# A four-layer graph network on eight cores: constants in two transfers, taps in three chunks, and a new order of calls

**Trace summary.** One profiled execution on the slowest core, in us unless ns is written; L12 is line 12 of the kernel. 1 busy time (PEld: TensorE's weight loads), 2 busy tenths in 40 slices (PEclk: granted clock), 3 DMA queues, 4 the chain that ended last, 5 costly groups with the idle time before them and its releaser, 6 DMA issues.

```text
span 157.0 us, 2832 instructions; the slowest of 8 cores (154.4 to 157.0 us)
## 1 busy us (share of the span) xinstructions
PE 127.6 (81%) x1077; PEld 94.9 (60%) x1077; DVE 105.1 (67%) x286; ACT 71.5 (46%) x131; POOL 53.0 (34%) x60
## 2 busy tenths in 40 slices
PE   0529789999999999798597799998898993897900
PEld 0128668865876684586596485697586573566800
DVE  0259999699184922686658847678779376529893
ACT  3127860013420128965503492491245893599400
POOL 7200039970232300214040266242235333142522
PEclk9999999999999999999789955799995799999975
DMA  5999994000000000000000000000000000000013
GB/s 139 204 263 314 323 257 130 0 4 0 0 2 0 0 4 0 0 2 0 0 4 0 0 4 0 0 2 4 2 4 0 0 0 0 4 0 4 4 32 100
DMA packets 5459, 7.10 MB, mean 45 GB/s; under 512 B 314, under 2 KB 3653, under 8 KB 5446
## 3 DMA queue, kind: packets, MB, share of 16 engines
q1 hardware_dynamic: 5446, 6.93, 15.6%
HBM read 6.40 MB, written 0.52 MB: 44 GB/s over the span
## 4 chain that ended last, share of the span: by engine, by line
PE 64%; DVE 12%; ACT 6%; DMA 5%; POOL 5%; issue 4%; SPq 1%; POOLq 0%; DVEq 0%; ACTq 0%
PE gat_ps L463 7%; PE bank_b L293 6%; PE bank_b L295 6%; PE bank_b L294 6%; DMA wf<-in_weights 5%; PE bank_c L361 5%; PE gat_ps L454 4%; PE bank_d L490 3%; PE bank_b L500 2%; ACT big L763 2%; PE bank_c L500 2%; POOL rs L877 2%; PE bank_a L432 2%; PE bank_b L432 2%; PE bank_c L432 2%
## 5 line engine op out<-in xcount | busy, mean ns | idle before, releaser
L875 POOL TENSOR_SCALAR rs<-mv 128x1 f32<-128x1 f32 (+3 forms) x14 | 6.7, 477 | 45.4 <-DVE mv L1066 45.4
L293 PE MATMUL bank_b<-rounded,w_hi 128*128 128x512 f32 x37 | 16.3, 441 | 3.9 <-DVE w_lo L955 3.9
L463 PE MATMUL gat_ps<-early,big 128*128 128x66 f16 x512 | 16.9, 194 | 0.0
L463 PEld LDWEIGHTS gat_ps<-early,big 128*128 128x128 fp8e5 x512 | 16.3, 98 | 0.9 <-issue 0.6
L869 POOL TENSOR_TENSOR big<-big 128x512 f32<-128x512 f32 x8 | 12.7, 1602 | 8.0 <-ACT big L706 8.0
L295 PE MATMUL bank_b<-rounded,w_lo 128*128 128x512 f32 x37 | 14.8, 401 | 0.0
L294 PE MATMUL bank_b<-rounded,w_hi 128*128 128x512 f32 x37 | 14.8, 401 | 0.0
L1138 DVE TENSOR_TENSOR big<-big,mask 128x512 uint32<-128x512 uint32 x16 | 12.6, 800 | 2.9 <-ACT big L763 2.9
L889 POOL TENSOR_TENSOR early<-early 128x1056 f16<-128x1056 f32 x4 | 8.8, 2192 | 8.4 <-ACT early L755 8.4
L877 POOL TENSOR_TENSOR rs<-rs,mhalf 128x1 f32<-128x1 f32 (+3 forms) x14 | 11.1, 795 | 1.2
L293 PEld LDWEIGHTS bank_b<-rounded,w_hi 128*128 128x128 f32 x37 | 7.1, 192 | 7.2 <-issue 5.9
(11 more groups left out here) (288 smaller groups left out, 298.8 us busy)
## 6 DMA issues: line engine op xcount, KB each, us to landing
big<-in_adjT SPq DMA_DIRECT2D x2, 1024.0 KB, 13.2
l_w<-in_l_w SPq DMA_DIRECT2D x2, 640.0 KB
wf<-in_weights SPq DMA_DIRECT2D x2, 576.0 KB, 10.8
early<-in_xT SPq DMA_DIRECT2D x2, 256.0 KB, 4.6
wf<-in_weights SPq DMA_DIRECT2D x1, 512.0 KB, 9.1
out<-early SPq DMA_DIRECT2D x4, 128.0 KB, 1.9
gat_w<-in_gat_w SPq DMA_DIRECT2D x1, 264.0 KB, 12.6
wf<-in_weights SPq DMA_DIRECT2D x1, 192.0 KB, 3.5
```

The lines of the kernel that those rows point to most:

```text
L293: pe.matmul(out, w(wc, 0), hi, start=first, stop=False)
L463: mm = pe.matmul(gat_ps[:, it, h * XY:(h + 1) * XY], m.s[:, h, jt, it * P:(it + 1) * P], part[:, jt, h, :], start=False, stop=(jt == NT - ...
```

**Starting point.**

| what | us |
|---|---|
| three runs: median (lowest to highest) | 159.88 (159.59 to 160.94) |
| the profiled execution, its own time | 159.32 |
| its span in the trace (slowest core) | 157.0 |
| TensorE busy (PE) | 127.6 (81%) |
| VectorE busy (DVE) | 105.1 (67%) |
| ScalarE busy (ACT) | 71.5 (46%) |
| GpSimd busy (POOL) | 53.0 (34%) |

**Task.**

```python
x = layernorm(x + gnn0(x, adj))   # 1x1 conv, 17-tap conv, exp(-distance)*adj messages, GRU
x = layernorm(x + gat1(x, adj))   # 4-head attention with edge term, leaky relu, bias
x = layernorm(x + gcn2(x, adj))   # 5 groups of the first 25 nodes: relu(A (x W1) + b1), again with W2, weighted sum
x = layernorm(x + gat3(x, adj))   # 4-head attention where adj > 0

# gnn0, cut
h = relu(bn1(conv1(xT)));  x_conv = relu(bn2(conv2(h)) + xT)          # conv2: 17 taps
s = x @ w_se.T + b_se;     A = exp(-|s_i - s_j|^2) * adj
x_nmp = A @ relu(x @ w_msg.T + b_msg)
r, z, n = gates([x_conv, x_nmp], x);  out = (1 - z) * n + z * x
```

**Modification.** The constants' transfer is split: the columns that hold the norms' factors and the scores' biases (`KC:KM`) come first, and the identity and the pair mask come later under a semaphore of their own. The 17 taps come in chunks of 4, 6 and 7 instead of 9 and 8, and the first of them is loaded ahead of graph 1's input. On TensorE, ScalarE, GpSimd and VectorE the same calls stand in a new order, all through the kernel; two orders of masked heads change with it. No call is added or dropped. The diff, cut to its core:

```diff
-G1_MASKED, G3_MASKED = ((0, 2, 1, 3), (0, 2, 1, 3)), ((0, 1, 2, 3), (0, 1, 2, 3))
+G1_MASKED, G3_MASKED = ((0, 2, 1, 3), (0, 1, 2, 3)), ((1, 0, 2, 3), (0, 1, 2, 3))
...
-TAP_SPLIT = C2 + 9 * D
-CHUNKS = ((0, C2), (C2, TAP_SPLIT), (TAP_SPLIT, CG), (CG, NW))
+CUTS = (0, C2, C2 + 4 * D, C2 + 10 * D, CG, NW)
+CHUNKS = tuple(zip(CUTS, CUTS[1:]))
...
             load_x(0)
             load_w(0)
-            sp.dma_start(consts[:, :], a["consts"]).then_inc(small_in, 16)
+            sp.dma_start(consts[:, KC:KM], a["consts"][:, KC:KM]).then_inc(small_in, 16)
+            load_w(1)
             load_x(1)
-            load_w(1)
             load_w(2)
+            load_w(3)
+            sp.dma_start(consts[:, KI:KC], a["consts"][:, KI:KC]).then_inc(ident_in, 16)
+            sp.dma_start(consts[0:NODES, KM:NK], a["consts"][0:NODES, KM:NK]).then_inc(ident_in, 16)
             sp.dma_start(row_consts[:, :], a["rows"].partition_broadcast(P)).then_inc(rows_in, 16)
             load_adj(0)
-            load_w(3)
+            load_w(4)
...
@@ TensorE's list @@
             conv1(0)
             scores0(0)
-            conv1(1)
-            scores0(1)
             messages(0)
             pe.wait_ge(const_ready, N_CONST)
+            conv2(0, 0, 4)
             distance(0, 0)
-            conv2(0, 0, 5)
+            scores0(1)
+            conv2(0, 4, 5)
             distance(0, 1)
             distance(0, 2)
+            conv1(1)
             distance(0, 3)
-            distance(1, 0)
-            score_weights()
             conv2(0, 5, 9)
             conv2(0, 9, 13)
             conv2(0, 13, TAPS)
-            distance(1, 1)
-            distance(1, 2)
             gates_x(0)
             aggregate(0)
-            distance(1, 3)
+            distance(1, 0)
             gates_conv(0)
+            distance(1, 1)
             gates_last(0)
             messages(1)
+            distance(1, 2)
             conv2(1, 0, 3)
-            turn_adjacency()
...
@@ ScalarE's list @@
             round_weights(0)
+            relu_h(0)
             round_weights(1)
-            relu_h(0)
             score_rows(0)
-            score_rows(1)
-            relu_h(1)
-            exp_distance(0, 0)
             round_weights(2)
             round_weights(3)
+            exp_distance(0, 0)
...
@@ VectorE's list @@
             round_x(0)
+            rest_x(0)
             norm_scales()
-            rest_x(0)
-            round_x(1)
-            rest_x(1)
+            split_weights(0)
             norm_shifts()
-            split_weights(0)
-            split_weights(1)
             round_h(0)
             rest_h(0)
+            split_weights(1)
+            round_x(1)
             distance_sides(0)
...
+            norm_apply(ln0, 0, 0, y_tile, graphs[0].x_in)
+            adjacency_rows()
+            make_mask(0)
+            make_minus_mask(0)
             adjacency_turned()
+            split_nm(1)
...
```

More of the change, by code:

```diff
@@ L348, in conv2 @@
                 for k in range(lo, hi):
-                    pe.wait_ge(w_split, 2 if C2 + (k + 1) * D <= TAP_SPLIT else 3)
+                    pe.wait_ge(w_split, 1 + [C2 + k * D < end for _, end in CHUNKS].index(True))
                     mm = mm3(bank_b, C2 + k * D, m.h_hi[:, k:k + N], m.h_lo[:, k:k + N], k == 0, k == TAPS - 1)
@@ L365, in gates_x @@
                 m = graphs[b]
-                pe.wait_ge(w_split, 4)
+                pe.wait_ge(w_split, len(CHUNKS))
                 pe.wait_ge(msg_sum, b + 1)
@@ L388, in transpose_y @@
             def transpose_y(b):
+                pe.wait_ge(ident_in, 16 * 2)
                 pe.wait_ge(y_ready, b + 1)
@@ L544, in _ @@
             conv2(0, 13, TAPS)
-            distance(1, 1)
-            distance(1, 2)
             gates_x(0)
             aggregate(0)
-            distance(1, 3)
+            distance(1, 0)
             gates_conv(0)
+            distance(1, 1)
             gates_last(0)
             messages(1)
+            distance(1, 2)
             conv2(1, 0, 3)
-            turn_adjacency()
             conv2(1, 3, 5)
+            distance(1, 3)
+            conv2(1, 5, 7)
             transpose_y(0)
-            conv2(1, 5, 7)
+            score_weights()
             aggregate(1)
             conv2(1, 7, 9)
+            conv2(1, 9, 11)
             pe.wait_ge(exp_done, NT * B)
             transpose_x(g1, 0, 0, gat_bank[0])
-            conv2(1, 9, 11)
             conv2(1, 11, 13)
+            turn_adjacency()
             pe.wait_ge(gp_step, 3)
@@ L570, in _ @@
             left_row(g1, 0, 0, gat_bank[2])
+            conv2(1, 13, 15)
+            turn_max(g1, 0, gat_bank[0])
             left_row(g1, 0, 1, gat_bank[3])
+            spread_max(g1, 0, gat_bank[0])
+            conv2(1, 15, TAPS)
             pe.wait_ge(g1.proj_sb, 1)
             left_row(g1, 0, 2, gat_bank[1])
[L574 to L579, removed]
             gates_x(1)
@@ L582, in _ @@
             gates_last(1)
+            mask_sums(g1, 0, 3)
+            pe.wait_ge(g1.t_ready, 1)
+            left_row(g1, 0, 3, gat_bank[0])
+            mask_sums(g1, 0, 1)
             mask_sums(g1, 0, 2)
-            mask_sums(g1, 0, 3)
             transpose_y(1)
             mask_sums(g1, 0, 0)
-            mask_sums(g1, 0, 1)
-            head_sums(g1, 0, 0)
             head_sums(g1, 0, 2)
             head_sums(g1, 0, 3)
+            head_sums(g1, 0, 0)
             head_sums(g1, 0, 1, last=True)
@@ L594, in _ @@
             project(g1, 1, 1, bank_b)
+            turn_max(g1, 1, bank_b)
             pe.wait_ge(g1.proj_sb, 3)
             left_row(g1, 1, 0, bank_a)
-            turn_max(g1, 1, bank_b)
+            spread_max(g1, 1, bank_b)
+            l2_bias(0, bank_d)
             l2_read(0, bank_c)
-            l2_bias(0, bank_d)
-            spread_max(g1, 1, bank_b)
             pe.wait_ge(g1.t_ready, 3)
@@ L609, in _ @@
             l2_out(0, bank_c, bank_d)
+            mask_sums(g1, 1, 3)
             mask_sums(g1, 1, 2)
+            mask_sums(g1, 1, 1)
             mask_sums(g1, 1, 0)
-            mask_sums(g1, 1, 1)
-            mask_sums(g1, 1, 3)
             head_sums(g1, 1, 0)
+            head_sums(g1, 1, 1)
             head_sums(g1, 1, 2)
-            head_sums(g1, 1, 1)
-            head_sums(g1, 1, 3, last=True)
             pe.wait_ge(og_step, 3)
             transpose_x(g3, 0, 0, bank_c)
+            head_sums(g1, 1, 3, last=True)
+            transpose_x(g3, 0, 1, bank_d)
             project(g3, 0, 0, bank_c)
-            transpose_x(g3, 0, 1, bank_d)
             project(g3, 0, 1, bank_d)
@@ L629, in _ @@
             l2_bias(1, bank_a)
-            spread_max(g3, 0, bank_d)
             pe.wait_ge(*g1.compared(1, 3))
             l2_read(1, bank_b)
+            spread_max(g3, 0, bank_d)
             pe.wait_ge(g3.t_ready, 1)
@@ L636, in _ @@
             l2_hidden(1, bank_a)
-            l2_support(1, bank_b, bank_a)
             pe.wait_ge(*g3.compared(0, 0))
             left_row(g3, 0, 2, bank_c)
-            mask_sums(g3, 0, 1)
+            l2_support(1, bank_b, bank_a)
             l2_out(1, bank_b, bank_a)
-            mask_sums(g3, 0, 3)
             pe.wait_ge(*g3.compared(0, 1))
             left_row(g3, 0, 3, bank_d)
-            mask_sums(g3, 0, 2)
+            mask_sums(g3, 0, 1)
             mask_sums(g3, 0, 0)
-            head_sums(g3, 0, 0)
+            mask_sums(g3, 0, 3)
             pe.wait_ge(*g3.compared(0, 0))
@@ L651, in _ @@
             transpose_x(g3, 1, 0, bank_c)
+            mask_sums(g3, 0, 2)
             pe.wait_ge(*g3.compared(0, 3))
@@ L658, in _ @@
             pe.wait_ge(og_step, 4 + 3)
+            left_row(g3, 1, 1, bank_b)
+            turn_max(g3, 1, bank_d)
+            pe.wait_ge(og_step, 4 + 3)
             left_row(g3, 1, 0, bank_a)
-            turn_max(g3, 1, bank_d)
             spread_max(g3, 1, bank_d)
+            head_sums(g3, 0, 0)
             head_sums(g3, 0, 1)
-            pe.wait_ge(og_step, 4 + 3)
-            left_row(g3, 1, 1, bank_b)
             pe.wait_ge(g3.proj_sb, 3)
@@ L672, in _ @@
             mask_sums(g3, 1, 3)
+            mask_sums(g3, 1, 1)
             mask_sums(g3, 1, 0)
-            mask_sums(g3, 1, 1)
+            head_sums(g3, 1, 0)
             head_sums(g3, 1, 1)
-            head_sums(g3, 1, 0)
             head_sums(g3, 1, 2)
@@ L791, in _ @@
             round_weights(0)
+            relu_h(0)
             round_weights(1)
-            relu_h(0)
             score_rows(0)
-            score_rows(1)
-            relu_h(1)
-            exp_distance(0, 0)
             round_weights(2)
             round_weights(3)
+            exp_distance(0, 0)
             exp_distance(0, 1)
             exp_distance(0, 2)
+            relu_h(1)
+            score_rows(1)
             exp_distance(0, 3)
+            round_weights(4)
+            round_nm(0)
             exp_distance(1, 0)
             exp_distance(1, 1)
[L805 to L808, removed]
             gate_r(0)
             gate_z(0)
```

(145 more changed lines are left out.)

15 lines of the change are left out of this document (4 added, 11 removed).

**Forecast.** TensorE was taken to bound the kernel from 17.70 to 73.00 us, with the only large reserve in front of the first convolution. 4 us off there and net nothing behind gave 155.9 us, range 153.0 to 159.0.

**Outcome.** Faster: a run takes 7.3% less time than it did.

The changed kernel takes 148.55 us (median of 6 runs, 147.12 to 151.34); the kernel before takes 159.74 us beside it (159.17 to 160.94). The ratio, taken from the fast executions alone, is 0.9273, with a 95% interval of 0.923 to 0.9317. It is faster by 11.2 us, far more than forecast. The profiled execution took 147.12 us, with a span of 145.3 us on its slowest core; the eight spans of before were 154.4 to 157.0 us, and those of after are 140.0 to 145.3 us.

What follows compares the result with a forecast made beforehand.

Steps and rivals of the forecast that it cites:

- The head of the kernel: In front of the first convolution: relu, first weights' split and four taps come earlier; 4 us off expected.
- Dense TensorE work carries it to 73 us: From first convolution to 73.00 us: TensorE, busy 53.84 us of 55.30, passes on the head's 4 us gain.
- Behind that: net nothing: Behind 73 us: 1 us gained by fewer idle gaps, 1 us lost to masks VectorE makes between 43.70 and 73.00 us.
- The way to the other side: First attention: VectorE's masks delay rows, factors, masked heads; loses the 4 us and 1 more, 161 us; slower by over 1%: 0.07.

**Why the prediction was wrong.**

The prediction was 155.9 us with a range from 153.0 to 159.0; the kernel took 148.55 us. The direction was right and the size was not: 4 us were forecast and 11.2 came. Two steps failed: the sum for the head of the kernel was too small, and everything behind the head was put at nothing.

**The main cause of the 11.2 us** is that TensorE, which sets the end, gets its first convolution tap 7.0 us sooner (10.5 us, not 17.5). With the loads and the lists up to the first attention's projections (the first part) put back, and the rest (the second part) left as changed, the kernel was 8.2 us slower than the changed one. The second part weighs nearly as much: with it put back and the first left as changed, the kernel was 7.2 us slower, and the intervals of the two overlap. What it brings is shorter waits in the attention stages. With both parts the cores also spend less time at half clock (1.2 GHz).

**The head of the kernel (forecast: 4 us off, measured: 5.9 us).** The mechanism was as forecast: the relu of graph 0 left its place behind the rounding of nine taps (11.95 to 7.12 us), the first weights' split left its place behind graph 1's input (10.06 to 5.26 us), and a chunk of four taps, loaded ahead of graph 1's input, arrives in time. Two things that held the first tap back went unnamed. The relu also needs the norm's shifts, which VectorE made only behind graph 1's input:

```profile
9.98 0.16 DVE L1280 TENSOR_TENSOR bn_sh<-consts,bn_t 128x2 f32<-128x2 f32 x1
```

And on TensorE the first tap stood behind the first distance, which waited for its scores until 17.22 us; in the new list four taps stand ahead of it. The term was mis-sized. I moved the four taps forward (2.8 us), one triple of graph 1 (the three matmuls of one product) back (0.7 us) and added 2 us for an earlier start. The first tap moved by 7.0 us, and not one but two triples of graph 1, six matmuls of 0.23 us or 1.4 us, moved behind it, which leaves 5.6 us. Two cores with the same pattern of clocks, one with the first part as before and one fully changed, differ by 5.9 us. I also priced nothing for the slow start: before, the nine matmuls of the scores and graph 1's first convolution ran 0.43 us apart, from 10.8 to 14.7 us, behind a wait of 3.9 us; after, the six of graph 1 run 0.23 us apart, behind 3 us of taps without a gap. Which of the moves in the head bring how much was not tested one by one.

**"Dense TensorE work carries it to 73 us" (held with the second part, not without it).** With the first part alone and the rest of the lists as before, the kernel took 156.33 us, 4.4 us faster than before. On one and the same core graph 0's gates ended 5.8 us sooner and graph 1's 4.4: the old second part took some of the gain back. With both parts, graph 1's gates end 8.1 us sooner.

**"Behind that: net nothing" (this step failed).** I set 1 us of fewer gaps against 1 us for the masks on VectorE. In the profile of the slowest core 4.7 us more came off behind the first tap (11.7 less 7.0), and the second part alone, with the old head, made the kernel 3.4 us faster and the median core 10 us faster (146.2 against 156.2 us). Two of its pieces were tested by putting them back into the changed kernel. The chain on VectorE at graph 1's hand-over from the third to the fourth layer had taken 6.6 us and takes 4.3; with it as before the kernel was 4.1 us slower, of which a core with the same pattern of clocks as one of the changed kernel shows 2.2. TensorE's wait for graph 1's first layer had been 2.4 us and is 1.1 us, filled with two pieces of the first attention's matmuls (a left row and one more group of mask sums); with the filling taken out again it was 4.3 us slower. I looked at total busy time in these stretches and not at which wait ends last in each, though the waits of TensorE named both places.

**The clock (missing from the prediction).** Each of these two prices is well above the 1.4 or 2.3 us by which the wait or the chain grew. The granted clock had been 1.00 up to 76 us and then fell several times, and I took those falls as given. In the profile of before each core spent 23 to 26 us at half clock, in the changed one 11 to 21 us. What a fall costs is seen in the changed kernel, in the stretch from the third layer of graph 0 to that of graph 1: 24.5 us on core 6, with about 10 us at half clock, and 20.3 us on core 2, with none.

```profile
81.54 4.30 PE L494 MATMUL bank_d<-zt,l_w 128*128 128x25 f32 x20
106.02 3.07 PE L494 MATMUL bank_a<-zt,l_w 128*128 128x25 f32 x20
...
80.40 2.31 PE L494 MATMUL bank_d<-zt,l_w 128*128 128x25 f32 x20
100.68 3.04 PE L494 MATMUL bank_a<-zt,l_w 128*128 128x25 f32 x20
```

With the wait of 2.5 us opened again, six of eight cores fell to half clock behind it; with 1.1 us none did. The Trainium skill, "TensorE: Matmul & The Clock Gate", section "HAM oscillation — how this bites in real kernels", describes waits of TensorE that bring the clock gate back, so that the next group of matmuls starts cold. These runs agree in that, but the waits there are longer than the 2.4 to 2.5 us that sufficed here, and the measurement decides. How much of the 11.7 us on the slowest core is clock was not separated: that core still had such a fall (24.5 us in this stretch, as before) and spent 21 us at half clock in all, against 26. The median core, with 12 us at half clock, gained more, 14 us, but the metric takes only the slowest.

**The way to the other side.** It had the masks on VectorE delay the first attention and cost 5 us. Both masks and one minus mask were made between 32.4 and 38.2 us before, when graph 0's convolution had just ended; they stand between 48 and 61 us now, and the stage in which they stand, from the end of graph 0's gates to that of graph 1's, takes 29.5 us against 30.7 before. In the new list TensorE was busy 29.50 us of 29.50 there.

**The transfers and the lists need each other.** The new loads alone gave 161.19 us, ratio 1.0062; the new lists with the old loads 153.72 us; both 148.55 us. My sum treated them as one thing, rightly, as neither can be priced alone.

What stays open: why some cores fall and others do not under the same list was not tested; nor was the second part beyond the two pieces named; and the 11.2 us cannot be split exactly, since pieces taken out one at a time cost 4 to 8 us each and sum to more than the whole.

**What to carry to other kernels.**

When one engine is busy nearly everywhere, find the few places where it waits, and ask for each what one call in another engine's fixed list stands in front of it; here a relu, a split and four taps moved up, with a smaller first chunk of weights and the rest of the head's list put in order behind them, and the whole was worth about 6 us. Price a wait of TensorE by what its clock does behind it as well as by its length, and fill it with work that is ready: here a wait of 2.5 us cut to 1.1 us was worth 4.3 us. On several cores, look at the spans and clocks of all of them: a change can take 10 us off most and 3.4 us off the metric.

**What the runs showed of the hardware.**

- The same list gave different clocks on different cores of one execution: with the wait opened again, cores took from 140.7 us (mean clock 0.959) to 150.8 us (0.908). The Trainium skill, "TensorE: Matmul & The Clock Gate", section "What's actually happening", says that the gate's window runs free of the kernel's start, so that the point of change varies. That would fit; no run here isolates it.
- TensorE's wait for graph 1's first layer, in all profiles: at 1.0 to 1.1 us (the changed kernel and three others, with the second part alone, with the old loads and with the old hand-over) no core of 32 fell to half clock in the 5 us behind it. At 2.4 us eight of eight fell in the kernel before; at 2.5 us six of eight with the wait opened again, five of eight with the new loads alone, and with the first part alone three of the six cores that were not granted 0.81. No size between was tried.
- The record says 1.00 from the start of the span, yet early matmuls of 128x512 ran 0.43 us apart (10.8 to 14.7 us before; 6.0 to 7.5 us after) and later ones 0.23 us. In the first 15 us the granted clock on record and the pace of the matmuls do not agree here.
- With the first part alone, two cores of one die were granted 0.81 for long stretches, a level beside the two of every other trace here; that kernel's slowest core in that profile was one of them.
